# Six of eight stacked operands of a decoder layer moved from TensorE to DMA transfers, with selectors made on chip and orders laid anew

## The chip, the cores and the metric

The kernel runs on the 8 cores of one Trainium2 chip. Each core computes two of the sixteen sequences on its own; nothing is exchanged between cores. The metric is device time in microseconds of the slowest core. Before the change the median of three runs is 132.03 us (130.32 to 132.75).

## What is computed

One decoder layer with layer norms behind each part: causal self attention (16 heads of 16), cross attention onto a context (16 heads of 16, with biases), and a gated feed-forward block of 768 hidden features, on 16 sequences of 256 tokens and 256 features. Cut to what matters:

```
qkv = x @ w_qkv                                    # per head q, k, v of 16
scores = einsum('...hqd,...hkd->...hqk', q, k) / 16;  causal mask;  attn = softmax(scores)
x = layernorm(x + (attn @ v) @ w_o)
qh, kh, vh = x @ Wq.T + bq,  ctx @ Wk.T + bk,  ctx @ Wv.T + bv
x = layernorm(x + (softmax(qh @ kh.T * 16 ** -0.5) @ vh) @ Wo.T + bo)
h = silu(x @ wg.T) * (x @ wu.T)                    # integer weights times 1/127
x = layernorm(x + h @ wd.T)
```

## The kernel before

**Stages.** A core works through four attention stages, s0 and s1 (self attention of its first and second sequence) and c0 and c1 (cross attention), then the feed-forward of both sequences. Steps have names such as `scores.c0.3` (kind, what, number; here the scores of head 3 of stage c0). Each engine has its own table of steps (`TABLES`), written out by hand and walked in that order. What one engine must wait for is counted from the tables: each step raises a semaphore, and a step of another engine waits for the count. In the PE table a number behind the colon is the PSUM bank; a step on a bank waits until the bank's last tenant has been drained.

**High and low parts.** Products need more precision than one pass gives, so operands are kept as a rounded part and a rest (`_hi`, `_lo`). `round.*` steps make them from what is loaded (ACT rounds at L545, then DVE at L622 or POOL at L734 subtracts). `project.sq0` and its likes are 12 matmuls (L364) that give the queries or keys of one sequence; ACT (L551, L554) and DVE (L630, L633) drain them into `projected_q_hi`, `projected_q_lo`, `projected_k_hi`, `projected_k_lo`.

**Stacked operands.** For the scores each pair of heads has a slot of 64 rows per head in `stack_q`, `stack_sk` or `stack_ck`: 16 rows of the high part, 16 of the other factor's kind and 16 more, and a row 48 that holds the negated row maximum (queries' side) or 1.0 (keys' side). One matmul over 64 rows then gives the whole product with the maximum taken off. There are eight such operands: sq0, sk0, sq1, sk1, cq0, ck0, cq1, ck1. Each is built by four `stack` steps of four matmuls (L422 and L423) against a matrix of zeros and ones, `select`, that puts rows where they belong, and four drains by ACT (L571) or DVE (L644). The ones of row 48 come with the bias column in these drains. So there are 128 matmuls and 32 drains in all.

**Maxima.** `scores` (L437, or L440 and L441 with a causal mask) are reduced by DVE (L657; L662 and L664 for the causal ones). After eight heads `maxima` transposes the negated maxima (L451), ACT copies them (L564), and SP sends them to rows 48 and 112 of `stack_q` (L340). `exps` (L462, L464, L467) of these eight heads wait for that transfer. ACT takes the exponentials (L585), POOL masks the causal ones (L762), `weigh` multiplies with the values (L484), and normalise (L493), turn (L499) and output (L508) give the rows that are normed.

**Loads.** SP issues all its loads first, one behind the other (L317 to L331), and then its eight sends of maxima. POOL issues `select` (536 KB) and the mask at its start, and `gate_up` (1536 KB) and `down_w` (768 KB) in one piece each, ahead of the step `round.sv`. PE begins with 25 matmuls on an idle tile (L369).

Of the kernel before, what the change touches and what calls it, by code (L numbers as in the profile page):

```python
# [6 lines left out]
P = 128  # L7
# [17 lines left out]
SELECT_AT = {("q", "hi"): HD, ("k", "hi"): 0, ("q", "lo"): 4 * P + HD, ("k", "lo"): 4 * P + 3 * HD}  # L25
SELECTS = 8 * P + 3 * HD
# [11 lines left out]

STAGE_BEFORE = {"s1": "s0", "c0": "s1", "c1": "c0"}
# [9 lines left out]
FEED_FORWARD_BEFORE = ("round", "sv", 0)  # L49

WARM_UPS = 25
# [8 lines left out]
        scores.s1.3:0.4:3.5:4.6:2 exps.s0.7:5 weigh.s0.0:6 exps.s0.8:7.9:0.10:3 scores.s1.7:5.8:1 exps.s0.11:6  # L60
        weigh.s0.1:2 maxima.s1.0:7 scores.s1.9:4 exps.s0.12:0.13:5.14:3.15:6 scores.s1.10:1.11:2.12:7 weigh.s0.2:0
        scores.s1.13:4.14:3.15:1 exps.s1.0:5.1:6 weigh.s0.3:2 exps.s1.2:7.3:5.4:4.5:0.6:1.7:6 maxima.s1.1:2
        normalise.s0.1:3.0:7 weigh.s1.0:5 turn.s0.1:2.0:1 exps.s1.8:6.9:3.10:0.11:7 weigh.s1.1:4
        exps.s1.12:1.13:6.14:0.15:3 output.s0.0:2.1:1 weigh.s1.2:3.3:7 project.ck0.0:0 normalise.s1.0:2.1:6
        transpose.x1.0:4.1:1 project.ck1.0:3 turn.s1.1:5.0:7 stack.ck0.0:2 project.cq0.0:6 output.s1.1:0 stack.ck0.1:1
        output.s1.0:4 stack.cq0.3:5.0:7.1:3 stack.ck1.0:2 stack.cq0.2:6 scores.c0.0:0.1:5.2:4.3:7 stack.ck1.1:1
        transpose.x1.3:2.2:3 stack.ck0.2:5.3:7 stack.ck1.2:1 scores.c0.4:4.5:3.6:6.7:2 project.cq1.0:0
        scores.c0.8:1.9:4.10:5.11:6.12:7 maxima.c0.0:3 stack.ck1.3:2 value.cv.0:1 stack.cq1.1:0.2:2.0:5
        scores.c0.13:3.14:6.15:4 exps.c0.0:7.1:0.2:2.3:1 value.cv.1:5 maxima.c0.1:3 stack.cq1.3:7 scores.c1.0:4.1:6
        exps.c0.4:2.5:1 scores.c1.2:0.3:3 exps.c0.6:5 weigh.c0.0:7 exps.c0.7:4 scores.c1.4:2 exps.c0.8:3  # L70
        scores.c1.5:5.6:1 exps.c0.9:6.10:7 scores.c1.7:0 exps.c0.11:4 weigh.c0.1:2 exps.c0.12:3.13:6 scores.c1.8:1
        exps.c0.14:7 scores.c1.9:0 maxima.c1.0:4 exps.c0.15:5 scores.c1.10:2.11:3.12:1.13:7 weigh.c0.2:4.3:0
        scores.c1.14:5.15:6 exps.c1.0:2.1:1.2:4.3:7 normalise.c0.0:3.1:0 maxima.c1.1:5 exps.c1.4:6.5:1.6:2.7:4
        turn.c0.0:3.1:5 weigh.c1.0:0 exps.c1.8:7.9:2.10:4.11:3 output.c0.0:1.1:6 weigh.c1.1:5
# [745 lines left out]
```

## Time and profile before

| | us |
|---|---|
| median of 3 runs | 132.03 |
| profiled execution, its own time | 131.56 |
| its span on the slowest core (core 1) | 129.7 |
| spans of all cores | 125.6 to 129.7 |

The spans of the eight cores lie within 4.1 us of each other, and both dies have the same median within 0.2 us. All rows further down are those of core 1. A time in them is counted from the start of the span. "Busy" of PE counts matmuls that overlap in the pipeline, so the price of a matmul in a dense stretch is read from the distance between starts, not from its duration.

### The profile page before, as it was taken

To read this page: it belongs to the slowest core of one execution; us is meant where nothing else is said; L and a number is where in the kernel's file an instruction comes from. 1 tells how busy PE (TensorE), PEld (TensorE's weight loads), DVE (VectorE), ACT (ScalarE), POOL (GpSimd) and SP (SyncE) were. 2 spreads that over 40 slices of the span, in tenths; PEclk is the share of its full clock that TensorE was granted. 3 is DMA by queue.
4 is the path that set the end of the run, shared out by engine and by line. 5 is a ranking of instruction groups with operands and counts; after the bars stand their busy time and mean duration, and the time that the engine had idled before them with its cause. 6 is when DMAs were issued, how large, how long until landed. Compare 5 with 4: busy or idle time off the path is not lost.

```text
span 129.7 us, 2944 instructions; the slowest of 8 cores (125.6 to 129.7 us)
## 1 busy us (share of the span) xinstructions
PE 115.7 (89%) x1065; PEld 95.2 (73%) x1065; DVE 88.7 (68%) x296; ACT 78.8 (61%) x181; POOL 39.9 (31%) x74
## 2 busy tenths in 40 slices
PE   6992999890999899999999999999999899999950
PEld 2462989880898566779998899776765589999840
DVE  0223289971558894069498999799908368999992
ACT  3203655690539896974848749897897830866200
POOL 7000035100084697988117100000003003245331
PEclk9999999998559999999999999999999999999996
DMA  3899993498000000000000000000000000000013
GB/s 111 136 234 263 265 315 123 124 273 334 2 5 3 3 8 3 0 0 8 0 0 3 5 0 3 3 5 3 0 8 0 0 0 5 0 3 0 8 40 121
DMA packets 3839, 7.83 MB, mean 60 GB/s; under 512 B 528, under 2 KB 1744, under 8 KB 3696
## 3 DMA queue, kind: packets, MB, share of 16 engines
q1 hardware_dynamic: 3344, 4.59, 12.8%
q0 software_dynamic: 480, 3.04, 7.6%
q8 instruction: 9, 0.15, 0.5%
q14 instruction: 6, 0.05, 0.1%
HBM read 7.04 MB, written 0.52 MB: 58 GB/s over the span
## 4 chain that ended last, share of the span: by engine, by line
PE 60%; DVE 16%; DMA 13%; ACT 4%; issue 2%; POOL 1%; SPq 1%; POOLq 1%; DVEq 0%
PE psum L364 11%; PE psum L520 9%; DMA probs<-weights_dram 7%; PE psum L484 7%; DMA stack_q<-max_t 6%; PE psum L508 5%; PE psum L422 5%; PE psum L423 4%; PE psum L437 4%; DVE psum L664 4%; PE psum L462 4%; PE psum L493 3%; DVE psum L662 2%; ACT probs L585 2%; PE psum L451 2%
## 5 line engine op out<-in xcount | busy, mean ns | idle before, releaser
L585 ACT ACTIVATE probs<-psum 128x384 f32<-128x384 f32 (+1 forms) x64 | 30.4, 548 | 5.9 <-PE psum L467 4.5
L657 DVE TENSOR_REDUCE neg_max<-psum 128x2 f32<-128x512 f32 x32 | 19.8, 684 | 0.7 <-PE psum L437 0.6
L753 POOL TENSOR_TENSOR rstd_x<-spread_x,half 128x1 f32<-128x1 f32 x8 | 4.7, 587 | 41.8 <-DVE spread_x L709 41.8
L762 POOL TENSOR_SCALAR_AFFINE_SELECT probs<-probs 128x256 f32<-128x256 f32 x32 | 12.3, 407 | 16.9 <-ACT probs L585 16.8
L664 DVE CUSTOM_DVE_ANT_0 psum<-psum,causal 128x256 f32<-128x256 f32 x32 | 14.9, 467 | 0.0
L662 DVE CUSTOM_DVE_ANT_0 psum<-psum,causal 128x128 f32<-128x128 f32 x32 | 10.3, 323 | 5.2 <-PE psum L441 5.0
L571 ACT ACTIVATE stack_q<-psum 128x512 fp32r<-128x512 f32 x16 | 9.0, 602 | 4.7 <-PE psum L423 4.5
L462 PE MATMUL psum<-stack_q,stack_sk 64*128 64x256 f32 x32 | 7.1, 373 | 3.8 <-DMA stack_q<-max_t 3.6
L520 PE MATMUL psum<-turned_x_hi,gate_up 128*128 128x256 f32 x48 | 10.3, 295 | 0.0
L520 PE MATMUL psum<-turned_x_lo,gate_up 128*128 128x256 f32 x48 | 9.6, 282 | 0.0
L364 PE MATMUL psum<-turned_x_hi,w_hi 128*128 128x256 f32 x24 | 7.2, 302 | 2.6 <-DVE w_lo L622 2.6
L422 PE MATMUL psum<-projected_k_hi,select 128*128 128x256 f32 x32 | 9.2, 315 | 0.1
L484 PE MATMUL psum<-probs,values_cv 128*32 128x256 f32 x128 | 8.4, 384 | 0.0
L423 PE MATMUL psum<-projected_k_lo,select 128*128 128x256 f32 x32 | 8.4, 287 | 0.0
L422 PE MATMUL psum<-projected_q_hi,select 128*128 128x256 f32 x32 | 8.3, 292 | 0.0
L369 PE MATMUL psum<-idle 128*128 128x512 bf16 x25 | 7.2, 458 | 1.1 <-DVE idle L612 1.1
L462 PEld LDWEIGHTS psum<-stack_q,stack_sk 64*128 64x128 f32 x32 | 4.4, 199 | 5.0 <-issue 4.4
L508 PE MATMUL psum<-w_whole,o_turned 128*128 128x256 f32 x32 | 8.0, 388 | 0.0
L423 PE MATMUL psum<-projected_q_lo,select 128*128 128x256 f32 x32 | 7.9, 280 | 0.0
L520 PEld LDWEIGHTS psum<-turned_x_hi,gate_up 128*128 128x128 f32 x48 | 7.5, 191 | 0.6 <-issue 0.4
L437 PE MATMUL psum<-stack_ck,stack_q 64*128 64x256 f32 x64 | 7.6, 306 | 0.0
L520 PEld LDWEIGHTS psum<-turned_x_lo,gate_up 128*128 128x128 f32 x48 | 7.5, 191 | 0.0
(126 smaller groups left out, 342.2 us busy)
## 6 DMA issues: line engine op xcount, KB each, us to landing
gate_up<-gate_up_dram POOLq DMA_DIRECT2D x1, 1536.0 KB, 9.1
probs<-weights_dram SPq DMA_DIRECT2D x3, 256.0 KB, 9.1
down_w<-down_dram POOLq DMA_DIRECT2D x1, 768.0 KB, 10.4
select<-selectors_dram POOLq DMA_DIRECT2D x1, 536.0 KB, 9.4
o_un<-x_turned_dram SPq DMA_DIRECT2D x2, 256.0 KB, 6.9
r<-ctx_turned_dram SPq DMA_DIRECT2D x2, 256.0 KB, 8.7
values_cv<-weights_dram SPq DMA_DIRECT2D x2, 256.0 KB, 8.9
w_whole<-weights_dram SPq DMA_DIRECT2D x2, 256.0 KB, 9.9
```

Of the source, the lines that this page charges most:

```text
L364: last = nc.tensor.matmul(dst, l(k), r(k), start=(n == 0), stop=(n == len(terms) - 1))
L422: nc.tensor.matmul(dst, select[:, at_high:at_high + P], high[:, b, t // 4, :], start=True, stop=False)
L423: last = nc.tensor.matmul(dst, select[:, at_low:at_low + P], low[:, b, t // 4, :], start=False, stop=True)
L437: last = nc.tensor.matmul(bank[:, qt * SEQ:(qt + 1) * SEQ], q[rows, t, base + qt * P:base + (qt + 1) * P], k[rows, t, base:base + SEQ], st ...
L462: nc.tensor.matmul(bank[:, 0:SEQ], k[rows, t, base:base + P], q[rows, t, base:base + SEQ], start=True, stop=True)
L484: last = nc.tensor.matmul(bank[c * 32:(c + 1) * 32, first_q:SEQ], v[:, QT * b + kt, 4 * n + c, :], probs[:, probs_slot(("exps", what, 4 * ...
L508: last = nc.tensor.matmul(bank[:, 0:D], o_turned[:, n, k, :], w_whole[:, WHOLE.index(name), k, :], start=(k == 0), stop=(k == DK - 1))
L520: last = nc.tensor.matmul(bank[:, 0:SEQ], gate_up[:, int(kind == "up"), k, n * P:(n + 1) * P], part[:, what, k, :], start=((part, k) == te ...
L585: nc.scalar.activation(probs[:, probs_slot(step), 0:width], bank[:, 0:width], ACT.Exp, scale=CROSS_SCALE if what[0] == "c" else SELF_SCALE ...
L657: nc.vector.tensor_reduce(neg_max[:, par, :, at], bank.rearrange("p (t k) -> p t k", t=QT), AX, ALU.max, negate=True).then_inc(sem["row_ma ...
L662: nc.vector.tensor_tensor_reduce(bank[:, 0:P], bank[:, 0:P], causal[:, P:2 * P], -1.0, -MASKED, ALU.add, ALU.min, accum_out=neg_max[:, par ...
L664: nc.vector.tensor_tensor_reduce(bank[:, P:3 * P], bank[:, P:3 * P], causal[:], -1.0, -MASKED, ALU.add, ALU.min, accum_out=neg_max[:, par, ...
```

## The change

Only sq0 and sk0 are still built by matmuls. The other six operands (`SENT`) are built by DMA transfers from SBUF to SBUF, which SP issues: of a projected operand, `sendhi` copies the high part into two of the three blocks of 16 rows and `sendlo` the low part into the third, each for both halves of 64 partitions, so 4 + 2 transfers of 128 KB, 768 KB for one operand. For this the columns of the four projection matrices are permuted on the host (`slots`). SP waits for the ACT drain ahead of `sendhi` and for the DVE drain ahead of `sendlo`, and for the queries of the cross stages also for the `exps` that read `stack_q` before. `scores` of a sent operand wait for all six transfers. The row of ones comes from two small loads that POOL issues.

`select` is made on chip by POOL (a memset and four affine selects) instead of being loaded. Loads are steps of the SP and POOL tables. `gate_up` and `down_w` are loaded in six and three pieces of 256 KB, in the middle of the POOL table, six of them with a wait on a step of stage c0 (`PACE`). There are 19 warm-up matmuls instead of 25. All five tables are laid anew.

```diff
+SENT = ("sq1", "sk1", "cq0", "cq1", "ck0", "ck1")
+ROW_BLOCKS = {"q": {"high": (0, 1), "low": (2,)}, "k": {"high": (1, 2), "low": (0,)}}
+PIECE = 512
+PACE = {("gate_up", 3): ("row_max", ("scores", "c0", 1)), ("gate_up", 4): ("row_max", ("scores", "c0", 6)),
+        ("gate_up", 5): ("row_max", ("scores", "c0", 11)), ("down", 0): ("exps", ("exps", "c0", 3)),
+        ("down", 1): ("exps", ("exps", "c0", 9)), ("down", 2): ("exps", ("exps", "c0", 14))}
-WARM_UPS = 25
+WARM_UPS = 19
...
     "pe": """
-        project.sq0.0:0 project.sk0.0:1 stack.sq0.1:2.2:3.0:4 stack.sk0.0:5.3:6.1:7.2:0
...
+        project.sk0.0:0 project.sq0.0:1 project.sq1.0:2 stack.sk0.0:3 stack.sq0.0:4 stack.sk0.1:5 stack.sq0.1:6
...
     "sp": """
-        maxima.s0.0.1 maxima.s1.0.1 maxima.c0.0.1 maxima.c1.0.1 norm.y0.1.0 norm.y1.1.0
+        load.x0.0 load.sq.0 load.sk.0 load.x1.0 load.ident.0 load.b_qk.0 load.sv.0 load.ctx0.0 load.ck.0 load.ctx1.0
+        load.cv.0 sendhi.sq1.0 sendlo.sq1.0 sendhi.sk1.0 sendlo.sk1.0 load.cq.0 load.b_vo.0 maxima.s0.0.1 load.so.0
+        load.x_in.0 maxima.s1.0.1 load.co.0 sendhi.ck0.0 sendlo.ck0.0 sendhi.cq0.0 sendlo.cq0.0 sendhi.ck1.0
+        sendlo.ck1.0 sendhi.cq1.0 maxima.c0.0 sendlo.cq1.0 maxima.c0.1 maxima.c1.0.1 norm.y0.0.1 norm.y1.0.1
...
+                if kind in ("sendhi", "sendlo"):
+
+                    part, b = kind[4:], int(what[2])
+                    if part == "hi":
+                        sp.wait_ge(sem["high"], AFTER["high"]["project", what, 0])
+                        src, blocks = projected[what[1]][0], ROW_BLOCKS[what[1]]["high"]
+                    else:
+                        sp.wait_ge(sem["drained_dve"], AFTER["drained_dve"]["project", what, 0])
+                        src, blocks = projected[what[1]][1], ROW_BLOCKS[what[1]]["low"]
+                    if what[0:2] == "cq":
+
+                        sp.wait_ge(sem["logits"], count_after("logits", heads_of("exps", "s" + what[2], 0, HEADS)))
+                    for block_row in blocks:
+                        for s in range(2):
+                            first = s * SLOT + block_row * HD
+                            sp.dma_start(stacks[what[0:2]][first:first + HD, :, cols(b)].bitcast(f32),
+                                         src[s * SLOT:(s + 1) * SLOT, b, :, :].bitcast(f32)).then_inc(sem["stack_sent_" + what], 16)
...
+                    for name in (what[0] + "q" + what[1], what[0] + "k" + what[1]):
+                        if name in SENT:
+                            if n == 0:
+                                pe.wait_ge(sem["stack_sent_" + name], STACK_SENT)
...
+            nc.gpsimd.memset(select[:].bitcast(f32), 0.0).then_inc(selected, 1)
+            pool.wait_ge(selected, 1)
+            for s in range(2):
+                for copy, first, last in ((0, HD, 3 * HD), (1, 3 * HD, 4 * HD)):
...
+                    nc.gpsimd.affine_select(out=blocks, in_=blocks, compare_op=ALU.not_equal, fill=1.0, base=-s * SLOT,
+                                            pattern=[[-1, FOURTHS], [0, (last - first) // HD], [-FOURTHS, HD]],
+                                            channel_multiplier=1).then_inc(selected, 1)
...
-            pool.dma_start(select[:], selectors).then_inc(arrived["select"], 16)
...
-                    pool.dma_start(flat(gate_up), w_gate_up).then_inc(arrived["gate_up"], 16)
-                    pool.dma_start(flat(down_w), w_down).then_inc(arrived["down"], 16)
+                if kind == "load":
+
+                    part = slice(n * PIECE, (n + 1) * PIECE)
+                    dst, src = {"gate_up": (flat(gate_up), w_gate_up), "down": (flat(down_w), w_down)}[what]
+                    if (what, n) in PACE:
+                        name, at = PACE[what, n]
+                        pool.wait_ge(sem[name], AFTER[name][at])
+                    pool.dma_start(dst[:, part], src[:, part]).then_inc(arrived[what], 16)
```

What this does to SP's queue around the first send of maxima: before, behind the load of the context's second half stand only loads.

```order
L317 DMA values_cv<-weights_dram 128x512
L329 DMA b_vo<-bias_vo_dram 128x512
L321 DMA w_whole<-weights_dram 128x512
L331 DMA x_in<-x_dram 128x4x256
L317 DMA x<-weights_dram 128x512
L321 DMA w_whole<-weights_dram 128x512
L340 DMA stack_q<-max_t 2x4x256 [waits drained_act] x8
```

In the changed kernel the transfers of sq1 and sk1 and two loads stand ahead of the first send of maxima (`stack_q<-max_t`).

```order
L346 DMA values_cv<-weights_dram 128x512
L362 DMA stack_q<-projected_q_hi 16x8x256 [waits high]
L362 DMA stack_q<-projected_q_hi 16x8x256 x3
L362 DMA stack_q<-projected_q_lo 16x8x256 [waits drained_dve]
L362 DMA stack_q<-projected_q_lo 16x8x256
L362 DMA stack_sk<-projected_k_hi 16x8x256 [waits high]
L362 DMA stack_sk<-projected_k_hi 16x8x256 x3
L362 DMA stack_sk<-projected_k_lo 16x8x256 [waits drained_dve]
L362 DMA stack_sk<-projected_k_lo 16x8x256
L346 DMA x<-weights_dram 128x512
L346 DMA b_vo<-bias_vo_dram 128x512
L368 DMA stack_q<-max_t 2x4x256 [waits drained_act] x2
```

Twelve new transfers have come between, and SP reaches the send of maxima only after them; three loads (`w_whole` twice, `x_in`) have moved behind it.

PE ahead of the first scores of the cross attention, before: the last selector matmuls, and a wait for drains only.

```order
L422 MATMUL psum<-projected_k_hi,select 128x256 [waits drained_dve,drained_act]
L423 MATMUL psum<-projected_k_lo,select 128x256
L422 MATMUL psum<-projected_k_hi,select 128x256
L423 MATMUL psum<-projected_k_lo,select 128x256
L422 MATMUL psum<-projected_q_hi,select 128x256 [waits drained_dve]
L423 MATMUL psum<-projected_q_lo,select 128x256
L422 MATMUL psum<-projected_q_hi,select 128x256
L423 MATMUL psum<-projected_q_lo,select 128x256
L437 MATMUL psum<-stack_ck,stack_q 128x256 [waits drained_act,drained_dve]
```

The same place in the changed kernel: turn, output, then the scores with a wait for two transfers (`stack_sent_ck0`, `stack_sent_cq0`).

```order
L529 MATMUL psum<-ident,o_tok 128x128 [waits drained_dve]
L529 MATMUL psum<-ident,o_tok 128x128
L529 MATMUL psum<-ident,o_tok 128x128 [waits drained_dve,unweighed]
L529 MATMUL psum<-ident,o_tok 128x128
L538 MATMUL psum<-w_whole,o_turned 128x256 [waits drained_act,unweighed]
L538 MATMUL psum<-w_whole,o_turned 128x256
L538 MATMUL psum<-w_whole,o_turned 128x256 [waits drained_act,unweighed]
L538 MATMUL psum<-w_whole,o_turned 128x256
L465 MATMUL psum<-stack_ck,stack_q 128x256 [waits stack_sent_ck0,stack_sent_cq0,drained_dve]
```

The selector matmuls are gone from here, and whatever stands behind the scores of c0 on PE (transposes, `project.cq1`, `exps`) now stands behind those transfers as well.

## Rows read from the trace of the kernel before

**Rows 1.** The page: busy time by engine, and granted clock in 40 slices.
```profile
PE 115.7 (89%) x1065; PEld 95.2 (73%) x1065; DVE 88.7 (68%) x296; ACT 78.8 (61%) x181; POOL 39.9 (31%) x74
PEclk9999999998559999999999999999999999999996
```

**Rows 2.** The chain that ended last: start us, us, what.
```profile
1.70 9.09 DMA probs<-weights_dram
...
24.72 7.74 DMA stack_q<-max_t
```

**Rows 3.** Five stretches: busy us (count) of each engine, clock, DMA share, GB/s.
```profile
0.00:32.50 32.50, 24.78 (x171) 19.20 (x171) 15.74 (x67) 14.54 (x25) 6.07 (x13) 0.99 0.77 218
32.50:49.00 16.50, 15.59 (x172) 12.77 (x172) 12.54 (x73) 12.26 (x30) 9.75 (x22) 0.82 0.01 3
49.00:68.50 19.50, 19.45 (x191) 16.66 (x191) 11.32 (x35) 13.53 (x35) 11.88 (x23) 1.00 0.01 2
68.50:92.80 24.30, 24.30 (x259) 20.05 (x258) 22.69 (x41) 19.47 (x42) 2.89 (x5) 1.00 0.01 2
92.80:130.00 37.20, 31.55 (x276) 26.50 (x274) 26.38 (x83) 18.99 (x52) 9.31 (x14) 0.96 0.05 16
```

**Rows 4.** The same stretches for line L422 alone (half of the selector matmuls).
```profile
32.50:49.00 16.50, 1.43 (x4) 1.04 (x4) 0.82 0.01 3
49.00:68.50 19.50, 3.79 (x14) 2.64 (x14) 1.00 0.01 2
68.50:92.80 24.30, 4.96 (x18) 3.39 (x18) 1.00 0.01 2
```

**Rows 5.** Timeline of PE ahead of the first cross scores: start us, us, line.
```profile
68.17 0.28 PE L422 MATMUL psum<-projected_q_hi,select 128*128 128x256 f32 x1
68.29 0.28 PE L423 MATMUL psum<-projected_q_lo,select 128*128 128x256 f32 x1
68.50 0.74 PE L437 MATMUL psum<-stack_ck,stack_q 64*128 64x256 f32 x8
```

**Rows 6.** Groups by line: count, busy us, mean ns, idle before.
```profile
L657 DVE TENSOR_REDUCE neg_max<-psum 128x2 f32<-128x512 f32 x32 | 19.8, 684 | 0.7 <-PE psum L437 0.6
L649 DVE TENSOR_TENSOR values_cv<-psum,b_vo 128x512 f32<-128x512 f32 x2 | 1.4, 687 | 0.4 <-PE psum L364 0.4
```

**Rows 7.** Line L657: durations, first and last start.
```profile
L657 DVE TENSOR_REDUCE neg_max<-psum x32: 682/683/694, 69.3 to 92.1; 128x2 f32<-128x512 f32 x32
```

**Rows 8.** Timeline of ACT and DVE: two roundings, two masked heads, a projection's drain.
```profile
6.15 0.62 ACT L545 CAST w_hi<-probs 128x512 fp32r<-128x512 f32 x1 [1.77 <-DMA probs<-weights_dram]
10.81 0.62 ACT L545 CAST w_hi<-probs 128x512 fp32r<-128x512 f32 x1 [4.04 <-DMA probs<-weights_dram]
18.27 0.47 DVE L664 CUSTOM_DVE_ANT_0 psum<-psum,causal 128x256 f32<-128x256 f32 x1
18.90 0.47 DVE L664 CUSTOM_DVE_ANT_0 psum<-psum,causal 128x256 f32<-128x256 f32 x1
64.08 0.84 ACT L551 ACTIVATE projected_q_hi<-psum,b_qk 128x256 fp32r<-128x256 f32 x2 [0.38 <-PE psum L364]
```

**Rows 9.** Short stretches, columns as in rows 3.
```profile
5.00:6.00 1.00, 1.00 (x7) 0.43 (x5) 0.11 (x1) 0.00 (x0) 0.00 (x0) 1.00 0.91 111
128.00:129.00 1.00, 0.00 (x0) 0.00 (x0) 0.00 (x0) 0.00 (x0) 0.00 (x0) 0.50 0.74 250
```

**Rows 10.** Issues of DMAs: KB each, median us from issue to landing.
```profile
y_dram<-r SPq DMA_DIRECT2D x4, 128.0 KB, 1.8
```

**Rows 11.** SP's issue of a send of maxima: duration in ns, min, median, max.
```profile
L340 SPq DMA_DIRECT2D stack_q<-max_t x8: 495/496/637, 24.7 to 93.8; - x8
```

**Rows 12.** PE at the first products, and the wait of PE for maxima.
```profile
1.06 7.22 PE L369 MATMUL psum<-idle 128*128 128x512 bf16 x25 [1.06 <-DVE idle L612]
12.30 0.35 PE L364 MATMUL psum<-turned_x_hi,w_hi 128*128 128x256 f32 x1 [2.59 <-DVE w_lo L622]
32.59 0.59 PE L462 MATMUL psum<-stack_q,stack_sk 64*128 64x256 f32 x2 [3.63 <-DMA stack_q<-max_t]
```

More of the change, by code:

```diff
@@ L60 @@
[L60 to L74, printed above, removed]
@@ new lines @@
+        maxima.s1.0:7 exps.s0.15:6 scores.s1.12:1.13:3.14:5.15:7 weigh.s0.2:0.3:6 exps.s1.0:4.1:2.2:0.3:1
+        normalise.s0.0:6.1:7 exps.s1.4:4.5:1.6:5.7:0 maxima.s1.1:3 turn.s0.0:2 weigh.s1.0:6 turn.s0.1:1
+        output.s0.0:7.1:0 exps.s1.8:3.9:2.10:4.11:1 weigh.s1.1:5 exps.s1.12:7.13:0.14:4.15:1 value.cv.1:3
+        transpose.x1.1:2.0:7 project.ck0.0:1 weigh.s1.2:4.3:0 project.cq0.0:2 normalise.s1.0:3.1:7 project.ck1.0:4
+        turn.s1.0:1.1:0 output.s1.0:5.1:6 scores.c0.0:3.1:2.2:7.3:1.4:0 transpose.x1.2:4 scores.c0.5:5
@@ new lines @@
+        stack.sq0.0.1 round.cv.0 round.sv.0 round.ctx0.0 round.ck.0 round.ctx1.0 project.sk1.0 stack.sk0.2
+        stack.sq0.3.2 value.sv.1 maxima.s0.0 value.sv.0 exps.s0.0.1.2 maxima.s0.1 exps.s0.3.6.4.7.5 weigh.s0.0
+        exps.s0.8.9.11.10 weigh.s0.1 exps.s0.12.13.14 maxima.s1.0 exps.s0.15 weigh.s0.2.3 exps.s1.0.3.2.1 round.cq.0
+        exps.s1.5.7 maxima.s1.1 turn.s0.0 exps.s1.4 turn.s0.1 exps.s1.6.10.11.8.9.12.15.14 transpose.x1.1 exps.s1.13
+        transpose.x1.0 project.ck0.0 weigh.s1.2.3.1.0 project.cq0.0 turn.s1.0 project.ck1.0 turn.s1.1 transpose.x1.2.3
@@ L94 @@
 """,
     "dve": """
-        round.x0.0 round.sq.0 round.sk.0 project.sq0.0 project.sk0.0 stack.sk0.3.1 scores.s0.0.1.2.6.3.4.7
-        project.sk1.0 scores.s0.5.8.9 project.sq1.0 scores.s0.12.11 stack.sk1.1 scores.s0.10.13.14 scores.s1.0.1
-        scores.s0.15 scores.s1.2 stack.sk1.3 scores.s1.3.4.6.5.7.8.9.10.11.12.13.15.14 normalise.s0.1.0 output.s0.0.1
-        stats.s0.1.0 norm.s0.1.0 normalise.s1.0.1 project.ck0.0 transpose.x1.1.0 project.ck1.0 project.cq0.0
-        output.s1.1 stats.s1.1 output.s1.0 stats.s1.0 norm.s1.1.0 scores.c0.1.3.2 transpose.x1.2.3
@@ L106 @@
-        split.1.3 down.0.1 split.1.5 stats.y0.1 down.0.0 stats.y0.0 down.1.1 norm.y0.1 stats.y1.1 down.1.0 stats.y1.0
-        norm.y0.0 norm.y1.1.0
+        round.x0.0 round.sk.0 round.sq.0 project.sk0.0 project.sq0.0 project.sq1.0 stack.sk0.1 scores.s0.0.3.5.7.2.4
+        project.sk1.0 scores.s0.1 stack.sk0.3 scores.s0.6.8.11.10.13.9.12.14.15 scores.s1.0 value.cv.0
+        scores.s1.1.2.4.3.5.6.7.8.10.11.9.12.15.14.13 normalise.s0.0.1 output.s0.0 stats.s0.0 output.s0.1 stats.s0.1
+        norm.s0.0.1 transpose.x1.1 value.cv.1 transpose.x1.0 project.ck0.0 normalise.s1.0 project.cq0.0 normalise.s1.1
```

174 lines of the change are left out of this document (92 added, 82 removed).

## Prediction

> **What bounds the kernel now.** I read the page first. PE is busy for 89% of the span and DVE for 68% [rows 1], which says little until it is split by stage, so I cut the span at the places where the limit changes [rows 3]. Up to 32.5 us the kernel loads and starts; 32.5 to 49.0 is the second half of the self scores, 49.0 to 68.5 the rest of the self attention up to the first cross scores, 68.5 to 92.8 all cross scores, then the tail. The chain of waits names two transfers in the front: 9.09 us for the third load and 7.74 us for a send of maxima of 8 KB [rows 2], behind which PE stands idle for 3.63 us [rows 12]. After it the clock is 0.56 of full speed for two slices of 3.2 us [rows 1], and the mean of that stretch is 0.82 [rows 3]. From 49.0 to 92.8 PE has no gap to speak of (19.45 of 19.5, 24.3 of 24.3), while from 68.5 DVE is nearly full too, 22.69 of 24.3 [rows 3]. So PE work removed between 49.0 and 68.5 should pay in full, and the same work removed behind 68.5 only down to DVE's bound.
>
> **What is removed.** A selector matmul takes 0.12 us from start to start (68.17, 68.29) [rows 5], not its 0.28 us of duration. 96 of 128 go, 11.5 us of PE. By stretch, line L422 has 4, 14 and 18 of them from 32.5 on [rows 4] and L423 as many: 8, 28 and 36 matmuls, or 1.0, 3.3 and 4.3 us. The drains that go are covered by the same stretches on ACT and, for a few, DVE.
>
> **What is added, and its unknown.** One operand takes six transfers of 128 KB. The nearest issue on SP, a send of maxima, takes 0.50 us [rows 11], so six take 3.0 us, and that is the floor of D, the time one operand takes to pass. For the data: the kernel's own stores, 128 KB each, land 1.8 us after issue [rows 10], and in their stretch the engines move 250 GB/s at a share of 0.74 [rows 9], 338 GB/s if full, or 2.3 us for 768 KB. That is below the floor. The other end: the slowest busy stretch of the trace moves 111 GB/s at a share of 0.91 [rows 9], which gives D = 786/111 = 7.1 us. The trace has no large transfer onto 16 partitions only. I take D = 3.0, because the stores are the nearest rows in size and in their 1 KB pieces, and the slow stretch lies in the start, where eight cores read from memory at once, which a copy inside a core does not do.
>
> Against this choice stands a rule. The Trainium skill, SBUF — State Buffer, section "Door 1: The DMA port swizzle", has transfers limited by the ports that their partitions reach, and measured 104 GB/s for partitions 0 to 15 where 128 partitions reach 328. No run here shows it. By it one operand would take 7.5 us, beyond the slow end.
>
> **Front, to the first exps (32.5 us now).** The third load landed at 10.81, and the second at 6.15 [rows 8]; between them 1.0 MB moved at the front's 218 GB/s [rows 3], three quarters of it the selector matrix, the mask and the load behind. With the matrix gone I put it 256 KB at that rate, 1.2 us, behind the second: 7.4. From its landing to its product is 1.5 us now (10.81 to 12.30) [rows 8, 12], so products start at 8.8, three projections of 1.4 us and four stack steps of 0.5 follow, and DVE's masked reductions start at 15.4 instead of 18.1. A head takes 0.63 us there (18.27 to 18.90) [rows 8]. For eight heads DVE also drains one projection and one stack and waits for `project.sk1` behind five roundings on ACT of 0.62 us (at 19.3), so the first maxima come at 22.1. SP has six issues for sk1 from 19.3 and two loads ahead: the send goes at 23.5 and lands at 25.7. That is a gain of 6.8 us. POOL's memset and selects are done while PE still waits for the load. Warm-ups last 19 x 0.289 = 5.5 us (25 take 7.22) [rows 12] and end at 6.6, so PE idles for 2.2 us; it idled for 2.59 before [rows 12] with the clock at full.
>
> **To the end of the self scores (49.0 now).** DVE is done with s0 at 22.1 + 8 x 0.63 = 27.1, and with 16 heads and a value drain of 0.7 [rows 6] at 37.9. I allow 1.6 us for its waits: 39.5. Gain 9.4, since the slow clock goes too.
>
> **To the first cross scores (68.5 now).** 3.3 us of selector matmuls go, but a value product of 1.4 us comes in, and the projections' ends set a new path: last product of cq0 (its drain starts at 64.08 now [rows 8], 15.1 behind 49.0; less 0.5 of selectors and 2.7 of products and transposes that move behind it, plus 1.4: 13.3 behind 39.5, 52.8), ACT 0.84 [rows 8], six issues 3.0, landing about 1.3 behind the last. That is 57.9. On PE normalise, `project.ck1`, turn and output, 4.4 us, lie beside these 5.1. What is queued behind the wait is everything of c0, and `project.cq1` too. First cross scores at 57.9, gain 10.6.
>
> **Cross scores and tail.** The reductions run from 69.3 to 92.1 [rows 7], 23.4 us with the last; 19.8 of this is their own work [rows 6], and two value drains of 0.7 [rows 6] have moved forward. I take 21.9: gain 1.5. The transfers of ck1 and cq1 lie beside them. The tail of 37 us has no selector matmul, and I give it nothing. Its loads of gate_up are early enough.
>
> **Sum.** 129.7 - 12.1 = 117.6 us of span; the profiled execution has 1.9 us around its span (131.56), so 119.5. The profiled execution is 0.5 us below the median.
>
> **Rivals.**
> *Slow copies, slower than before.* If a copy onto 16 partitions goes no faster than the slowest busy stretch, D is 7.1: sq1 passes at 14.3 to 21.4, sk1 to 28.5, two loads of 256 KB behind add 2.1, so the first maxima land at 32.0 as before and the slow clock stays. ck0 is then ready at about 59.0, both operands pass by 73.8, pieces of gate_up add 2.1, and the first cross scores stand at 76.5, 8 us late, with PE idle for some 10 us and another spell of half clock, 3 us. 129.7 + 8 - 1.5 + 3 = 139.2, or 141 with the rim. The stage's end moves by about 4 us for each us of D (two operands ahead of the maxima, two ahead of the scores), and the case decides at D = 5.7. For it speaks only that 16 partitions are few; against it that the 1 KB stores run at 338 GB/s. The page named above describes just this, and with its 7.5 us the sum would be 1.6 us higher.
> *In between.* D of 4 to 5.6: at 5 the first maxima land at 27.8, the cross scores stand at 65.8, and the time is about 128.
> *The clock falls behind the shorter warm-up.* If the load is 1 us later than I say, PE idles for 3.2 us, about as long as before the slow spell. The first products and stacks, 6 us of work, would take up to 3 us more: 122.5.
> *A transfer hidden, but no gain behind it.* If DVE is the bound from 32.5 to the tail, the removed 7.6 us of PE pay nothing and the front alone remains: 129.7 - 6.8 = 122.9, or 125. Against it: DVE is busy for 11.32 of 19.5 us up to 68.5 [rows 3].
>
> **How the numbers follow.** Forecast, with the clock rival and the last one, 0.60 (115 to 125); in between 0.17 (125 to 131); slow copies 0.23 (131 to 142). The range 115 to 134 takes in the first two and the edge of the third. Its lower end is the forecast with DVE's allowance and the landing of cq0 fully hidden, and 2 us of the tail's idle gone. About 2% is what a measurement of this kernel tells from no change, so faster means under 129.4: 0.60 and half of the in-between, 0.68; same 0.09; slower 0.23.
>
> **What would show it.** In the changed profile: transfers of a stack landing within 5 us of the first issue (D of 3) or 9 and more; the first send of maxima near 24 and PE's wait for it under 3 us; a clock of 1.0 from 30 to 40 us; PE's wait for `stack_ck` or `stack_q` below 1.5 us at the first cross scores, near 58 us; the reductions of L657's successor within 22 us. The prediction is wrong if any wait of PE for a stack transfer is over 4 us.

## The result, and the profile after

The changed kernel is slower: 150.76 us median (149.23 to 150.95) against 131.78 (130.32 to 132.75) in runs beside it, a ratio of 1.145 with a 95% interval of 1.132 to 1.158. The forecast was 119.5 us, with a range of 115 to 134. In some executions of any kernel here one die runs longer at a lower clock: ratios leave those out, medians and ranges take in all. The profiled execution took 149.23 us, its slowest core 147.2 us.

Busy time, clock and DMA share of that core (core 2), which answer to [rows 1]; the last line is the DMA share of the kernel before:

```profile
PE 115.5 (78%) x963; PEld 90.1 (61%) x963; DVE 89.1 (61%) x294; ACT 67.5 (46%) x159; POOL 47.7 (32%) x87
PEclk9996999996555999999755585555999999999999
DMA  5895099990700050299999549720320000000013
DMA  3899993498000000000000000000000000000013
```

PE executes 102 matmuls fewer and is busy just as long as before (115.7); ten slices show half clock, where before there were two. One slice is 3.7 us now and was 3.2. The DMA engines are full from 18 to 33 us, where before they had a trough of 3s and 4s from 19 to 26, and they are full or half full again from 63 to 96 us, where before they were idle. The chain of waits, beside [rows 2]:

```profile
1.72 7.27 DMA probs<-weights_dram
...
27.60 5.58 DMA stack_q<-max_t
...
68.63 9.19 DMA stack_q<-projected_q_lo
77.91 1.62 PE psum L465 x10
...
88.98 5.22 DMA stack_q<-max_t
```

The third load is sooner (8.99 instead of 10.79), but what followed it has eaten this up: the first maxima land at 33.18 instead of 32.46, and the first cross scores stand at 77.91 instead of 68.50 [rows 5]. The stretches, with the columns of [rows 3]:

```profile
10.00:16.50 6.50, 6.00 (x38) 6.03 (x39) 2.34 (x4) 1.87 (x5) 1.34 (x1) 0.74 0.43 151
16.50:33.00 16.50, 12.89 (x114) 11.76 (x112) 12.93 (x68) 8.54 (x16) 7.33 (x7) 1.00 0.94 129
33.00:60.00 27.00, 25.75 (x244) 19.36 (x245) 16.35 (x81) 17.24 (x44) 15.03 (x35) 0.75 0.17 51
60.00:78.00 18.00, 8.52 (x82) 6.76 (x80) 6.95 (x21) 4.33 (x12) 2.03 (x5) 0.83 1.01 126
78.00:95.00 17.00, 9.90 (x54) 7.71 (x56) 11.11 (x20) 1.97 (x5) 3.70 (x6) 0.60 0.86 131
95.00:122.00 27.00, 26.11 (x268) 17.44 (x267) 16.88 (x37) 21.80 (x49) 4.30 (x7) 0.86 0.13 31
```

In the second and fourth stretch the DMA engines are full (0.94, 1.01) and move 129 and 126 GB/s, loads included. At that rate the 786 KB of one operand (six times 131 KB) take 6.1 to 6.2 us, against the 3.0 of the forecast. SP's timeline, with ACT's copy of the first maxima put in, shows how long their send stands behind the rest: the copy ends at 26.53, and the send is issued at 27.60.

```profile
17.12 2.67 SPq L362 DMA_DIRECT2D stack_q<-projected_q_hi  x4
19.83 1.27 SPq L362 DMA_DIRECT2D stack_q<-projected_q_lo  x2
22.09 2.53 SPq L362 DMA_DIRECT2D stack_sk<-projected_k_hi  x4
24.66 1.27 SPq L362 DMA_DIRECT2D stack_sk<-projected_k_lo  x2
25.97 0.60 SPq L346 DMA_DIRECT2D x<-weights_dram  x1
26.17 0.36 ACT L596 CAST max_t<-psum 8x256 fp32r<-8x256 f32 x1 [0.85 <-PE psum L479]
26.61 0.94 SPq L346 DMA_DIRECT2D b_vo<-bias_vo_dram  x1
27.60 8.30 SPq L368 DMA_DIRECT2D stack_q<-max_t  x2
```

Six issues take 3.9 us, not 3.0; the two loads 1.6. From its issue the send takes 5.58 us to land. Two waits of PE sum up the change:

```profile
PE psum L492 <- DMA stack_q<-max_t: 11.0, 3, 6.5
PE psum L465 <- DMA stack_q<-projected_q_lo: 9.2, 1, 9.2
```

Columns are us in total, times, longest. The second is the wait of more than 4 us for a stack transfer that the prediction named as its refutation.

### The profile page after: what moved, and what is told of

Read it like the earlier page. It is cut to its first block, busy times and chain, and to the rows that moved or that the text cites. A ratio compares the mean times of both kernels' runs of the same rounds, so it can differ in the third digit from the quotient of the medians.

```text
span 147.2 us, 2742 instructions; the slowest of 8 cores (144.5 to 147.2 us)
## 1 busy us (share of the span) xinstructions
PE 114.1 (78%) x963; PEld 89.4 (61%) x963; DVE 89.1 (61%) x294; ACT 67.7 (46%) x159; POOL 47.5 (32%) x87
## 4 chain that ended last, share of the span: by engine, by line
PE 53%; DMA 21%; ACT 7%; DVE 7%; SPq 6%; issue 3%; POOLq 0%; POOL 0%; DVEq 0%
PE psum L514 11%; PE psum L392 10%; DMA stack_q<-max_t 9%; PE psum L550 7%; DMA stack_q<-projected_q_lo 6%; DMA probs<-weights_dram 6%; PE psum L465 5%; PE psum L492 5%; SPq L362 4%; PE psum L538 3%; PE psum L469 2%; PE psum L494 2%; ACT probs L617 2%; ACT w_hi L575 2%; PE psum L523 2%
## 5 line engine op out<-in xcount | busy, mean ns | idle before, releaser
L617 ACT ACTIVATE probs<-psum 128x384 f32<-128x384 f32 (+1 forms) x64 | 30.7, 554 | 16.5 <-PE psum L494 8.6
L465 PE MATMUL psum<-stack_ck,stack_q 48*128 48x256 f32 x64 | 12.1, 404 | 9.3 <-DMA stack_q<-projected_q_lo 8.7
L465 PEld LDWEIGHTS psum<-stack_ck,stack_q 48*128 48x128 f32 x64 | 9.3, 277 | 12.7 <-issue 11.4
L492 PE MATMUL psum<-stack_q,stack_ck 49*128 49x256 f32 x32 | 7.8, 362 | 6.0 <-DMA stack_q<-max_t 6.0
L492 PE MATMUL psum<-stack_q,stack_sk 49*128 49x256 f32 x32 | 8.1, 408 | 4.7 <-DMA stack_q<-max_t 4.7
L492 PEld LDWEIGHTS psum<-stack_q,stack_ck 49*128 49x128 f32 x32 | 5.4, 229 | 7.4 <-issue 7.2
L492 PEld LDWEIGHTS psum<-stack_q,stack_sk 49*128 49x128 f32 x32 | 5.4, 230 | 6.6 <-issue 6.2
L392 PEld LDWEIGHTS psum<-turned_x_hi,w_hi 128*128 128x128 f32 x24 | 5.7, 237 | 5.6 <-DVE w_lo L654 5.0
L514 PE MATMUL psum<-probs,values_sv 128*32 128x128 f32 (+1 forms) x128 | 8.8, 421 | 0.2 <-POOL probs L809 0.2
L625 ACT COPY o_un<-psum 128x256 f32<-128x256 f32 x16 | 5.6, 380 | 6.5 <-PE psum L514 6.5
L469 PE MATMUL psum<-stack_sk,stack_q 48*128 48x256 f32 x32 | 8.3, 418 | 0.0
L785 POOL DMA_DIRECT2D gate_up<-gate_up_dram x6 | 3.4, 571 | 14.6 <-DVE neg_max L689 14.6
```

The costliest lines, as they stand in the source:

```text
L392: last = nc.tensor.matmul(dst, l(k), r(k), start=(n == 0), stop=(n == len(terms) - 1))
L465: last = nc.tensor.matmul(bank[:, qt * SEQ:(qt + 1) * SEQ], q[rows, t, base + qt * P:base + (qt + 1) * P], k[rows, t, base:base + SEQ], st ...
L469: last = nc.tensor.matmul(bank[:, P:3 * P], q[rows, t, base + P:base + 2 * P], k[rows, t, base:base + SEQ], start=True, stop=True)
L492: nc.tensor.matmul(bank[:, 0:SEQ], k[rows, t, base:base + P], q[rows, t, base:base + SEQ], start=True, stop=True)
L514: last = nc.tensor.matmul(bank[c * 32:(c + 1) * 32, first_q:SEQ], v[:, QT * b + kt, 4 * n + c, :], probs[:, probs_slot(("exps", what, 4 * ...
L617: nc.scalar.activation(probs[:, probs_slot(step), 0:width], bank[:, 0:width], ACT.Exp, scale=CROSS_SCALE if what[0] == "c" else SELF_SCALE ...
```

## The experiments

Theory A: a copy onto 16 partitions passes slowly because they are neighbours, so spreading the same 16 rows takes the loss away. Rivals: the copies wait in SP's queue; their pieces or a path from SBUF to SBUF are slow; the lost clock alone does it. Each edit stands against the kernel named.

**The copies by themselves.** The kernel before, with groups of copies behind its last store, each group waited for.

```diff
+            places = [(s, row) for row in range(3) for s in range(2)]
+            for s, row in places:
+                first = s * SLOT + row * HD
+                sp.dma_start(to[first:first + HD, :, cols(0)].bitcast(f32), src[s * SLOT:(s + 1) * SLOT, 0, :, :].bitcast(f32)).then_inc(probe[0], 16)
...
+                first = s * SLOT + row
+                sp.dma_start(to[first:first + 46:3, :, cols(0)].bitcast(f32), src[s * SLOT:(s + 1) * SLOT, 0, :, :].bitcast(f32)).then_inc(probe[1], 16)
...
+                sp.dma_start(to[:, t, cols(0)].bitcast(f32), src[:, t % 2, t // 2 % 2, :].bitcast(f32)).then_inc(probe[2], 16)
...
+                sp.dma_start(to[first:first + HD, 0:4, :].bitcast(f32), wide[s * SLOT:(s + 1) * SLOT, 0:2 * SEQ].bitcast(f32)).then_inc(probe[3], 16)
```

> The kernel before, with copies from SBUF to SBUF added behind its last store, when the chip is otherwise idle: SP issues a group, waits until it has landed, and goes on. Groups of six copies of 128 KB: first onto 16 neighbouring partitions in 1 KB pieces (as the changed kernel sends an operand), then onto every third of 46 partitions, then from all 128 partitions onto all 128, then again onto 16 neighbours but in 2 KB pieces; and one copy of the first kind and one of the third alone. Its own output is that of the kernel before; only the time behind the stores is of interest. Theory A (the destination's few neighbouring partitions are the limit): about 7.5 us, 5, 5, 7.5, and 2.7 against 1.8 for the single ones. Theory B (any copy of this kind on the chip is slow, from its 1 KB pieces or from SBUF being both ends): the first three alike at about 7.5, and the fourth with its 2 KB pieces faster. Theory C (SP's issue of 0.61 us is all of it): 3.7 us and a landing, about 5, for all four.

The timeline of SP, start and length of the issues; a group starts when the one ahead has landed, and its time is the distance to the next:

```profile
128.27 3.96 SPq L354 DMA_DIRECT2D stack_sk<-projected_q_hi  x6
137.02 3.84 SPq L358 DMA_DIRECT2D stack_sk<-projected_q_hi  x6
142.97 3.75 SPq L361 DMA_DIRECT2D stack_sk<-projected_q_hi  x6
148.24 3.82 SPq L365 DMA_DIRECT2D stack_sk<-projected_q_hi  x6
156.62 0.57 SPq L367 DMA_DIRECT2D stack_sk<-projected_q_hi  x1
159.78 0.51 SPq L369 DMA_DIRECT2D stack_sk<-projected_q_hi  x1
```

Six copies of 128 KB take 8.75 us onto 16 neighbours (L354), 5.95 onto every third of 46 partitions (L358), 5.27 onto 128 (L361), and 8.38 onto 16 neighbours in 2 KB pieces (L365). One copy onto 16 takes 3.16 us. The other seven cores give the same within 0.15 us. The issues are alike in all four (3.8 to 4.0 us). Between the first two groups nothing differs but where the 16 partitions lie; the third also reads from 128 partitions instead of 64. What the issues hide, the DMA engines show (stretches of the first two groups, columns as in [rows 3]):

```profile
128.00:137.00 9.00, 0.00 (x0) 0.00 (x0) 0.00 (x0) 0.00 (x0) 0.00 (x0) 0.50 0.65 87
137.00:143.00 6.00, 0.00 (x0) 0.00 (x0) 0.00 (x0) 0.00 (x0) 0.00 (x0) 0.50 0.42 131
```

The same bytes occupy the engines for 5.9 us (0.65 of 9.0) onto neighbours and for 2.5 us (0.42 of 6.0) spread, so the spread group is mostly issue and landing. Theory A holds for the copies, and the rivals "pieces" and "SBUF to SBUF" fall.

**Rows spread over the partitions.** The changed kernel with row 3 x dimension + block instead of 16 x block + dimension, selectors to match.

```diff
-                            first = s * SLOT + block_row * HD
-                            sp.dma_start(stacks[what[0:2]][first:first + HD, :, cols(b)].bitcast(f32),
+                            first = s * SLOT + block_row
+                            sp.dma_start(stacks[what[0:2]][first:first + 3 * HD - 2:3, :, cols(b)].bitcast(f32),
...
```

> The changed kernel, with the rows of a stacked operand in another order: row 3d + block instead of 16 block + d, on both sides of the product, so each copy writes every third of 46 partitions instead of 16 neighbours. Same bytes, same number of copies, same pieces, same tables. Theory A (few neighbouring partitions are the limit): an operand passes in about 4 us instead of 6.5, the wait at the first cross scores falls from 9.2 us to 3 or 4, both waits for maxima get shorter, and the time falls from 150.8 to 134 to 140. Theory B (pieces or SBUF at both ends) and theory C (the issue): no change, 149 to 152.

139.61 us (138.98 to 140.26), at the upper edge of what theory A expected: 11 of the 19 us are back. The cores now differ, from 128.6 to 138.2 us. On the quickest, the chain reads

```profile
1.72 5.32 DMA probs<-weights_dram
...
8.55 4.48 PE psum L392 x36
...
23.78 2.65 DMA stack_q<-max_t
...
57.50 3.13 issue
60.63 1.42 PE psum L465 x10
```

and on the slowest

```profile
1.72 6.83 DMA probs<-weights_dram
...
10.06 6.03 PE psum L392 x36
...
27.46 3.73 DMA stack_q<-max_t
...
72.07 1.34 PE psum L465 x10
```

The loads differ by 1.5 us, the same 36 products take 4.48 or 6.03 us, and the first cross scores are 11.4 us apart. Ahead of them PE is idle for 4.1 and 4.3 us, for which the profile names no releaser; in the changed kernel it was 9.2. The longest wait for maxima is still 5.3 and 4.5 us.

**The sends of maxima on a queue of their own.** The changed kernel with the sends issued by ACT right behind their drain.

```diff
-                    sp.wait_ge(sem["drained_act"], AFTER["drained_act"][step])
-                    pairs = slice(n * GROUP_HEADS // 2, (n + 1) * GROUP_HEADS // 2)
-                    sp.dma_start(stacks[what[0] + "q"][MAX_ROW::SLOT, pairs, cols(int(what[1]))].bitcast(f32),
-                                 max_t[:, n, :].bitcast(f32)).then_inc(sem["max_sent_%s_%d" % (what, n)], 16)
...
+                    act.wait_ge(sem["drained_act"], AFTER["drained_act"][step])
+                    pairs = slice(n * GROUP_HEADS // 2, (n + 1) * GROUP_HEADS // 2)
+                    act.dma_start(stacks[what[0] + "q"][MAX_ROW::SLOT, pairs, cols(int(what[1]))].bitcast(f32),
+                                  max_t[:, n, :].bitcast(f32)).then_inc(sem["max_sent_%s_%d" % (what, n)], 16)
```

> The changed kernel, with the eight sends of maxima issued by ACT right behind its copy to max_t instead of by SP behind the copies of operands. If the sends are late because they stand behind copies in SP's order and queue, the two long waits of PE for maxima (5.6 and 5.2 us from issue to landing) fall to about 3 each and the time by 5 to 8 us, to 143 to 146. If the DMA engines themselves are the limit whoever issues, since copies of 6.5 us an operand fill them, the gain is under 2 us.

151.31 us (150.79 to 157.96), no gain. The send starts at 27.44, 0.04 us behind ACT's copy, and still takes 5.90 us to land:

```profile
27.44 5.90 DMA stack_q<-max_t
...
70.62 7.47 DMA stack_q<-projected_q_lo
```

The place in SP's order is not what costs. With the spread rows the same edit

> The kernel with rows by three, and the sends of maxima issued by ACT. In the changed kernel that did nothing, since the DMA engines themselves were full. With the copies faster, the sends should no longer find the engines full but still stand behind copies in SP's order: if so, the waits of PE for maxima (3.7 and 3.2 us from issue to landing) fall to 2 to 2.5 and the time from 139.6 to 136 to 138. If they do not matter either, 139 to 140.5.

gave 144.01 us (143.51 to 150.38), 4.4 us worse than spread rows alone and outside both expectations; why it is worse is open.

**Bytes away.** The changed kernel with one of eight pairs per transfer (16 KB); the operands are cleared at the start by POOL and DVE. It leaves out 7/8 of the operands, and reads from 16 partitions instead of 64. POOL's clearing makes the third set of products wait until 13.5 us, about a microsecond of its own.

```diff
-                            sp.dma_start(stacks[what[0:2]][first:first + HD, :, cols(b)].bitcast(f32),
-                                         src[s * SLOT:(s + 1) * SLOT, b, :, :].bitcast(f32)).then_inc(sem["stack_sent_" + what], 16)
+                            sp.dma_start(stacks[what[0:2]][first:first + HD, 0:1, cols(b)].bitcast(f32),
+                                         src[s * SLOT:s * SLOT + HD, b, 0, :].bitcast(f32)).then_inc(sem["stack_sent_" + what], 16)
```

> The changed kernel, with every copy of an operand cut to one of its eight pairs (16 KB instead of 128 KB). Number of copies, their issue, waits and all tables stay; the operands are cleared at the start (by POOL and DVE, while they wait for the first loads), so the scores from s1 on are not those of the reference. It takes the bytes away and leaves the issue. If the bytes are the cost and the working of the forecast holds otherwise, an operand passes in its issue time of 3.7 us and the time is 120 to 126. If the new tables themselves or SP's issue cost more than the removed matmuls give, it stays above 131.

136.19 us (133.52 to 138.22, and 130.15 to 132.68 beside it before the change), 10 us above the 120 to 126 us expected. Seven of eight bytes are worth 14.6 us of the 19, so the passing of the bytes is most of the loss, and something else keeps this kernel behind the one before. Its cores lie between 125.7 and 136.1 us.

**25 warm-ups again**, in the changed kernel, with spread rows, and with an eighth of the bytes.

```diff
-WARM_UPS = 19
+WARM_UPS = 25
```

> The changed kernel with 25 warm-up matmuls instead of 19, alone. If the half clock at 11 to 14 us comes from the gap of 3.9 us between the last warm-up and the first product, it goes and the first exps come 1 to 2 us sooner; since behind it stand rounds and copies that do not depend on PE, the total falls by 0 to 2 us, to 149 to 151.

> The changed kernel with the rows of a block laid at every third partition (as rows_by_three, 139.6 us) and with 25 warm-up matmuls instead of 19. Six warm-ups are 1.7 us, so they end near 8.4 us, beside the third load's landing (7.5 to 9). Theory F (part of what is left of the loss is the half clock that follows PE's idle stretch in front of the first products): no clock under 0.8 before the first maxima, all cores alike, 134 to 137 us. Rival G (the fall of the clock at 33 us comes from PE's wait for the maxima, whatever the front does): 139 to 140 us, unchanged.

> The changed kernel with each stack transfer cut to one eighth (16 KB; leaves out 7 of 8 parts of the operands, as a_eighth, 136.2 us, whose cores had spans from 126 to 136) and with 25 warm-ups instead of 19. Theory F (the cores with 136 us are those whose clock fell ahead of the first products): the cores come together near the fast ones, 126 to 129 us. Rival G (something behind the front divides them): 134 to 137 us, as before.

149.68, 138.99 and 135.05 us: 1.1, 0.6 and 1.1 us less, no more than the scatter of these runs. The last two are rival G's figures, and theory F falls: the half clock ahead of the first products is not what divides the cores. The last kernel shows best what the clock costs, on two cores of one execution. First core 0, then core 6, columns as in [rows 3]:

```profile
0.00:24.00 24.00, 21.50 (x145) 15.73 (x146) 13.14 (x44) 12.44 (x21) 16.98 (x23) 1.00 0.43 116
24.00:31.00 7.00, 6.43 (x61) 5.47 (x57) 6.64 (x40) 2.79 (x9) 3.30 (x6) 1.00 0.31 82
31.00:44.00 13.00, 12.87 (x166) 9.46 (x162) 10.85 (x64) 10.88 (x30) 9.25 (x22) 1.00 0.30 74
```

```profile
0.00:24.00 24.00, 20.40 (x143) 15.36 (x145) 13.10 (x44) 12.26 (x21) 16.97 (x23) 1.00 0.43 116
24.00:31.00 7.00, 6.62 (x63) 5.65 (x61) 6.82 (x40) 2.98 (x9) 3.38 (x7) 1.00 0.29 83
31.00:44.00 13.00, 12.93 (x118) 8.81 (x116) 9.40 (x58) 7.07 (x18) 5.10 (x13) 0.52 0.21 64
```

Up to 31 us they do the same work; then core 6 runs at half clock (0.52), issues 118 matmuls where core 0 issues 166, and reaches the cross scores at 66.0 instead of 61.2 us. Behind them both take the same time (65.0 and 64.7 us to the end of the span). One such spell costs 4.9 us. What made one core fall and not the other, these rows do not show.

**Issues away as well.** One transfer of 128 KB per operand instead of six; the rest of each operand is left out.

```diff
-STACK_SENT = 6 * 16
+STACK_SENT = 16
...
-                    for block_row in blocks:
-                        for s in range(2):
+                    for block_row in blocks[0:int(part == "hi")]:
+                        for s in range(1):
```

> The changed kernel with one transfer of 128 KB for each of the six operands in place of six (leaves out the rest of the operands; 19 warm-ups). It takes away five issues of 0.6 us each per operand besides the bytes. Theory H (SP's issues, 3.6 us an operand, are what is left once the bytes are gone): 125 to 129 us, at least 6 us under a_eighth. Rival F (the clock behind PE's idle stretches is what is left): 133 to 137 us, like a_eighth, with cores apart again.

129.85 us (124.68 to 130.72), about 6 us under the eighth: just outside the 125 to 129 of theory H, and far from the 133 to 137 of its rival. The cores still lie apart (121.8 to 128.2 us). The ratio to the kernel before is 0.962 (0.952 to 0.972), while by the medians there is no gain (130.4 beside it). So even with five of six copies gone the changed orders give no more than 4%.

**Idle matmuls in the gaps.** In the kernel with one transfer, and in the one with spread rows and 25 warm-ups, first many, then fewer.

```diff
+            def fill(count):
+                for _ in range(count):
+                    nc.tensor.matmul(bank[:, 0:SEQ], idle[:], idle[:].unsqueeze(1).broadcast_to([P, 2, P]), start=True, stop=True)
...
+                    fill(16 if (what, n) == ("c0", 0) else {"c0": 3, "c1": 2}.get(what, 0))
...
+                        fill(10 if what in ("s0", "c0") else 0)
```

> a_one (one transfer of 128 KB for each operand, the rest of the operands left out) with matmuls on zeros, results unused, put where PE waits: 16 ahead of the first cross scores, 3 ahead of each other head of c0, 2 ahead of each of c1, 10 ahead of each wait for a send of maxima in s0 and c0; 0.12 to 0.15 us each, about 18 us in all. Theory K (the removed selector matmuls had filled gaps that DVE and the sends leave, and without them the clock falls): clock 0.97 or more where it was 0.5 to 0.7 (62 to 78 us), all cores alike, 122 to 126 us against 129.9. Rival L (the gaps are DVE's and SP's and the clock is not what costs; the fillers come on top): 133 to 140 us.

> The changed kernel with rows laid at every third partition and 25 warm-ups (a_three_warm, 139.0 us) plus the same fillers; the output is whole. Theory K: the half clock spells behind 33 us and behind 62 us go or get short, 128 to 133 us. Rival L: 142 us or more, since the transfers of c0 and c1 set the pace and the fillers come on top.

> a_one (129.9 us; most of the operands left out) with fewer fillers: 8 ahead of the first cross scores, 1 ahead of each other head of c0, 8 ahead of each wait for a send of maxima in s0 and c0; 55 of 0.14 us, 7.9 us in all. Theory K (the half clock costs time; the fillers lie in gaps): 122 to 127 us, cores alike, clock 0.97 or more from 62 to 78 us. Rival L (they come on top by their sum, whatever the clock): 133 to 137 us.

> The whole changed kernel with rows at every third partition and 25 warm-ups (139.0 us) plus the same fewer fillers. Theory K: 131 to 136 us. Rival L, or the clock falls all the same since the waits for transfers are longer than the fillers: 140 us or more.

143.74 us with many in the kernel of one transfer, at a clock of 0.98 to 1.0 on every core of the profiled execution, and 139.83 with fewer, at 0.89 to 0.94; both are above even what rival L expected. In the other kernel it was 164.4 (149.63 to 165.81) and 146.82 (144.11 to 155.74). The granted clock and the fillers of the first:

```profile
PEclk9999999999999999999999999999999999999999
...
L392 PE MATMUL psum<-idle x133: 272/273/283, 28.1 to 98.0; 128*128 128x256 bf16 x133
```

Core 0 takes 138.6 us where it took 122.0 without them, 16.6 us for 133 fillers, 0.12 us for each. Theory K falls as it was put: the clock can be held, but what holds it costs more, and 55 fillers cost no less each (10.0 us by the medians). That a filler delays the chained step behind it is a reading of this; measured is only the sum.

**The kernel before, with parts of the change.** Its feed-forward loads issued late; selectors made on chip; and both.

```diff
-FEED_FORWARD_BEFORE = ("round", "sv", 0)
+FEED_FORWARD_BEFORE = ("exps", "s1", 12)
```

```diff
-            pool.dma_start(select[:], selectors).then_inc(arrived["select"], 16)
+            nc.gpsimd.memset(select[:].bitcast(f32), 0.0).then_inc(selected, 1)
...
+                    nc.gpsimd.affine_select(out=blocks, in_=blocks, compare_op=ALU.not_equal, fill=1.0, base=-s * HD,
...
```

> The kernel before with one line changed: POOL issues the loads of gate_up and down_w (2.3 MB) ahead of the mask of exps s1.12 instead of ahead of round.sv. This is the one part of the change that moves the feed-forward loads out of the front. Theory A says that the 7.7 us wait for the first maxima before was these loads: it falls to about 2.5 us, the half clock after it goes, and the time falls by 5 to 8 us, to 124 to 127. The rival, that the wait comes from the loads that SP itself has queued ahead of it: gain under 2 us.

> The kernel before with the selectors made on chip by POOL (the mask loaded first) and nothing else changed. It takes 512 KB of load out of the start. Theory M (the front is bound by loads before the third load): first maxima 1 to 3 us earlier and 126 to 130 us. Rival (the loads of gate_up and down_w behind it take the freed share, and only moving them helps): 130 to 132 us, no change.

> The kernel before with two parts of the change and nothing else: the late feed-forward loads (alone 127.3 us) and the selectors made on chip by POOL instead of a load of 536 KB. The third load landed at 10.8 to 11.7 us beside the selector load and at 9.0 in the changed kernel without it; so everything in the front should come 1.5 to 2.5 us sooner: 124.5 to 126.5. If the third load's time is set by other cores' traffic and not by this load, 127 to 128.

127.33 us (ratio 0.964, 0.952 to 0.976), 129.60 (0.981, 0.972 to 0.990, not clear of 2%) and 125.09 (0.959, 0.956 to 0.961). The last beats both kernels, with a clock of 0.99 to 1.0 on all cores. With the late loads PE, on the slowest core, no longer waits for the first maxima, for which it waited 3.63 us before [rows 12]; with the selectors alone their send still takes 7.36 us. So it was the feed-forward loads that held that send up.

The next table has starts in us, each on one core: of the first send of maxima, of the first cross scores, and of the first product of `gate_up` ("gate"). "Cross" is the time between the last two.

| kernel, core | first send | first cross scores | gate | cross | span |
|---|---|---|---|---|---|
| before, 1 | 24.7 | 68.5 | 103.0 | 34.5 | 129.7 |
| changed, 2 | 27.6 | 77.9 | 122.4 | 44.5 | 147.2 |
| spread rows, 1 | 27.5 | 72.1 | 113.4 | 41.4 | 138.2 |
| spread rows, 3 | 23.8 | 60.6 | 103.7 | 43.1 | 128.6 |
| an eighth, 25 warm-ups, 0 | 25.6 | 61.2 | 101.1 | 40.0 | 125.9 |
| one transfer, 0 | 25.3 | 58.0 | 97.2 | 39.2 | 122.0 |
| before with both parts, 0 | 23.6 | 61.9 | 96.4 | 34.5 | 123.2 |

## Why the prediction was wrong

**The term D, the cost of one operand, failed.** It was taken as 3.0 us, from six issues of a send's length and from stores that read 128 partitions [rows 9 to 11]. In the kernel it was 6.1 to 6.2 us by the rate of the full stretches. The nearest row in size was not the nearest in kind: a store of 128 KB lands in 1.8 us [rows 10], a copy of 128 KB onto 16 neighbouring partitions takes 3.16 from its issue to the next. The slow end, 7.1, was closer, and the break-even at 5.7 was passed. The reason given against it, that the slow stretch was slow for reading memory on eight cores, was not evidence of what a narrow destination does. The rule of the Trainium skill that was set against the choice, SBUF — State Buffer, section "Door 1: The DMA port swizzle", had the right direction: it has 104 GB/s for partitions 0 to 15. The full stretches here, which also carry loads, show 126 and 129, about a fifth more, and the copies by themselves 786 KB in 8.75 us, start and landing included. An estimate by that page's figure would have been some 143 us.

**The issues were under-priced too.** A copy's issue takes 0.65 us (six in 3.9 on SP's timeline above) where a send's 0.50 stood for it [rows 11]; 24 of them lie ahead of two deadlines.

**Front.** The third load was said to land at 7.4 and landed at 8.99 on the profiled core; on the quickest core of the spread rows it was 7.04, so the estimate lies within what the cores show. There the rest of the front's sum came out too: products at 8.55 (said 8.8), the send at 23.78 (23.5), landed at 26.4 (25.7). In the changed kernel the products started at 10.50 and the clock fell with them (0.74 up to 16.5 us), so the rival on the shorter warm-up came true as well; its price was put at up to 3 us, and 25 warm-ups gave back 1.1 us at most in three kernels.

**To the end of the self scores.** Said 39.5; the last masked reductions start at 47.4. The send landed 7.5 us later than said, 4.1 of it from its later issue (27.60, said 23.5) and 3.4 from its longer landing (5.58, said 2.2), and the half clock that was to go with PE's wait stayed: 0.75 in the mean from 33 to 60 us.

**First cross scores.** Said 57.9, measured 77.9. The slow-copy rival said 76.5. Two operands behind one another take 12 us at that rate and not 6, and ck1 shares the engines with cq0: from the first issue of ck0 (61.34) to the last landing of cq0 (77.82) it is 16.5.

**Cross scores.** Said 21.9 us for the reductions, a gain of 1.5. They took 30.4:

```profile
L689 DVE TENSOR_REDUCE neg_max<-psum x32: 679/682/694, 78.7 to 108.4; 128x2 f32<-128x512 f32 x32
```

This step failed for a second reason, which the slow-copy rival did not have either, and so it said 141 and not 151. `project.cq1`, its six copies and the send of c0's maxima form a chain inside the stage, at half clock (0.60 from 78 to 95 us). ACT has copied these maxima at 87.13; SP sends them at 88.98, behind four copies of cq1; they land at 94.20, and PE has waited 6.5 us for them. The expected 4.3 us of selector matmuls [rows 4] were removed and paid nothing.

The table has the size of it: with the changed orders the stage takes 39 to 45 us instead of 34.5, even where hardly a byte is copied. Three of these microseconds are order alone. From the last transposed maxima of the stage to the first product of `gate_up`, first before, then changed:

```profile
93.00:103.00 10.00, 9.63 (x107) 5.79 (x107) 4.81 (x15) 9.10 (x22) 1.20 (x2) 1.00 0.01 2
109.40:122.40 13.00, 12.17 (x123) 8.10 (x122) 6.33 (x20) 10.06 (x25) 1.11 (x2) 1.00 0.01 2
```

It is 13.0 us on all five cores with changed orders in the table and 10.0 on the two others, at full clock and with the DMA engines idle: 123 matmuls stand there instead of 107. Most of this is only moved, as from those maxima to the end of the span it is 37.8 us against 36.7. What is left of the stage's excess lies ahead of these maxima: 1.7 us with one transfer and 7.0 in the changed kernel. How much of that is clock and how much waiting is open: held at full clock by fillers, the stage paid for the fillers.

**Tail.** Said unchanged at 37 us; from the end of the reductions (109.1) to the end of the span it is 38.1.

By stage the miss of 29.6 us of span (147.2 against 117.6) is 8 up to the end of the self scores, 12 more to the first cross scores, 8.5 in the cross scores and 1 in the tail. Of the 19 us against the kernel before, spreading the rows gives back 11, taking seven of eight bytes away 14.6, and taking most issues away too about 21.

## What to carry to other kernels

Price a transfer by where the partitions of its destination lie, and not by its bytes alone: if no row has that shape, measure six copies by themselves before building on them, and if a part must be narrow, spread its rows. Work taken from an engine pays only where nothing takes its place in the chain: here 96 quick matmuls were replaced by copies that PE, SP and the sends of maxima all wait for. The parts of the change that only thinned the start (late loads, selectors made on chip) give 4% without the rest.

## What the runs showed of the hardware

- Every third of 46 partitions as destination takes 5.95 us for six copies of 128 KB, nearly the 5.27 of all 128, and 16 neighbours 8.75; pieces of 2 KB change little (8.38). The DMA engines are occupied for 2.5 us in the first of these and 5.9 us in the neighbours' group.
- With the DMA engines full, another queue for a send of 8 KB brings nothing: 5.90 us to land instead of 5.58.
- One half clock spell (0.52 over 13 us) cost 4.9 us, and of eight cores with one program some have it and some don't: their mean clock was 0.878 to 0.944, their spans 125.8 to 132.1 us.
- PE held busy with idle matmuls kept its clock at 0.98 to 1.0 on all cores, at the price of 0.12 us for each (133 of them); 55 left it at 0.89 to 0.94.
